# Attention scores by tiles of 32 rows, in four PSUM banks that self and cross attention share

### What is the reference?

```python
# self attention
h = (x - mu) / jnp.sqrt(var + EPS_LN) * ln_w + ln_b
qkv = (h @ qkv_w.T + qkv_b).reshape(B, N, 3, NUM_HEADS, HEAD_DIM)
q, k, v = (jnp.transpose(qkv[:, :, i], (0, 2, 1, 3)) for i in range(3))
q = q / jnp.maximum(jnp.linalg.norm(q, axis=-1, keepdims=True), EPS_NORM)
k = k / jnp.maximum(jnp.linalg.norm(k, axis=-1, keepdims=True), EPS_NORM)
attn = jax.nn.softmax(jnp.einsum('bhqd,bhkd->bhqk', q, k) * HEAD_DIM ** 0.5, axis=-1)
out = jnp.einsum('bhqk,bhkd->bhqd', attn, v)
x = _layernorm(x + (x + merge(out) @ out_w.T + out_b))
# cross attention
scores = jnp.einsum('bhqd,bhkd->bhqk', Q, K) / jnp.sqrt(dk)
scores = jnp.where(causal, scores, -jnp.inf); scores = jnp.where(pad, scores, -jnp.inf)
out = jnp.einsum('bhqk,bhkd->bhqd', jax.nn.softmax(scores, axis=-1), V)
x = _layernorm(x + merge(out) @ Wo.T)
```

### What does the change do?

The scores of all 16 heads are made in one stage, for self as for cross attention, on tiles of 32 array rows: tile j writes bank j of the shared four-bank tensor `ps_scores`, two heads from each chunk (`place_of` says where each head lies). The masked operand has two heads' columns per chunk instead of four. The softmax works on groups of two banks. Self scores wait until the cross probabilities have left the banks, cross scores until the self exponentials have (`BEHIND` says of which row). Everything else of a row goes through a single bank for each attention, so the projection to queries and keys and that to values are now two stages (`qk`, `v`). `S` is one buffer per group instead of one per row parity. The stage orders of all engines are new.

```diff
-HALF_P = P // 2
+TILE_HEADS = QUADRANT // HD
+BEHIND = 1
-        q_diag = two("q_diag", [P, DC, HALF_HEADS, P])
+        q_diag = two("q_diag", [P, DC, TILE_HEADS, P])
-        k_diag = two("k_diag", [P, DC, HALF_HEADS, P])
+        k_diag = two("k_diag", [P, DC, TILE_HEADS, P])
-        S = two("S", [P, HPC, P])
-        minus_max = two("minus_max", [P, HPC])
+        S = [sb(f"S{g}", [P, HPC, P]) for g in range(2)]
+        minus_max = two("minus_max", [P, 2, HPC])
-        ps_self = [attention.enter_context(nc.psum_tensor(f"ps_self{s}", [P, 2, BANK], F32)) for s in range(2)]
-        ps_cross = [attention.enter_context(nc.psum_tensor(f"ps_cross{s}", [P, 2, BANK], F32)) for s in range(2)]
+        ps_scores = attention.enter_context(nc.psum_tensor("ps_scores", [P, PER_TILE, BANK], F32))
+        ps_self = [attention.enter_context(nc.psum_tensor(f"ps_self{s}", [P, BANK], F32)) for s in range(2)]
+        ps_cross = [attention.enter_context(nc.psum_tensor(f"ps_cross{s}", [P, BANK], F32)) for s in range(2)]
+        def place_of(h):
+            c, at = divmod(h, HPC)
+            j, k = divmod(at, TILE_HEADS)
+            return j // 2, (j % 2) * HALF_HEADS + c * TILE_HEADS + k
+
+        def group_of_banks(g):
+            return ps_scores[:, 2 * g:2 * g + 2, :].rearrange("p b (h q) -> p (b h) q", q=P)
...
-            def diag(to, ps, bank, c, ready):
-                dve.tensor_tensor(to[:, c], ps[:, bank, c * P:(c + 1) * P].unsqueeze(1).broadcast_to([P, HALF_HEADS, P]),
-                                  headmask[:, :].unsqueeze(2).broadcast_to([P, HALF_HEADS, P]), ALU.mult).then_inc(ready[c], 1)
+            def diag(to, ps, c, ready):
+                dve.tensor_tensor(to[:, c], ps[:, c * P:(c + 1) * P].unsqueeze(1).broadcast_to([P, TILE_HEADS, P]),
+                                  headmask[:, :].unsqueeze(2).broadcast_to([P, TILE_HEADS, P]), ALU.mult).then_inc(ready[c], 1)
...
-            ORDER = (("self rstd", 0), ("cross out", 5), ("self norms", 1), ("self twice", 1), ("cross x1", 3),
-                     ("self out", 2))
+            ORDER = (("cross out", 4), ("self norms", 1), ("self out", 2), ("self twice", 0), ("self rstd", -1),
+                     ("cross x1", 3))
...
                 elif stage in ("exp0", "exp1"):
-                    c = int(stage[-1])
-                    act.wait_ge(max_ready[c], r + 1)
+                    g = int(stage[-1])
+                    if again or s == 1:
+                        act.wait_ge(PT_ps[g], r)
+                    act.wait_ge(max_ready[g], r + 1)
                     for h in range(HPC):
-                        b, at = divmod(h, HPC // 2)
-                        a = act.activation(S[s][:, h, :], ps[:, b, at * P:(at + 1) * P], ACT.Exp, bias=minus_max[s][:, h:h + 1])
-                    a.then_inc(P_ready[c], 1)
+                        a = act.activation(S[g][:, h, :], group_of_banks(g)[:, h, :], ACT.Exp, bias=minus_max[s][:, g, h:h + 1])
+                    a.then_inc(P_ready[g], 1)
...
-            ORDER = (("self x1_T", 3), ("self rows_T", 1), ("self scores1", 2), ("weights0", 0), ("cross exp1", 4),
-                     ("cross x2_T", 5), ("self sums", 2), ("weights1", 0), ("cross probs1", 4), ("cross v", 3),
-                     ("cross sums", 4), ("cross q", 3), ("self o_T", 2), ("cross o_T", 4), ("self units_T", 1),
-                     ("cross exp0", 3), ("self scores0", 1), ("cross probs0", 3))
+            ORDER = (("cross o_T", 4), ("self sums", 2), ("cross q", 3), ("weights1", 0), ("weights0", 0), ("cross x2_T", 4),
+                     ("self o_T", 2), ("cross exp1", 3), ("cross exp0", 3), ("cross probs1", 3), ("self x1_T", 2),
+                     ("cross probs0", 3), ("self units_T", 1), ("cross sums", 3), ("self rows_T", 0), ("cross v", 2),
+                     ("self exp1", 1), ("self exp0", 1))
...
-            ORDER = (("self row", 0), ("cross out", 5), ("piece0", 0), ("cross scores1", 4), ("cross norm", 5), ("piece1", 0),
-                     ("weights0", 0), ("self qkv", 1), ("self squares", 1), ("piece2", 0), ("cross gate", 5),
-                     ("cross probs1", 4), ("self xhat", 0), ("self sums_T", 2), ("piece3", 0), ("weights1", 0),
-                     ("cross k", 3), ("piece4", 0), ("cross sums_T", 4), ("self units", 1), ("cross scores0", 3),
-                     ("piece5", 0), ("self units_T", 1), ("self out", 2), ("piece6", 0), ("self norm", 2),
-                     ("cross probs0", 3))
+            ORDER = (("piece0", 0), ("cross out", 4), ("self sums_T", 2), ("piece1", 0), ("cross norm", 4),
+                     ("cross scores1", 3), ("cross scores0", 3), ("piece2", 0), ("cross gate", 4), ("self v", 1),
+                     ("self out", 2), ("piece3", 0), ("self units", 1), ("self norm", 2), ("self xhat", 0),
+                     ("cross probs1", 3), ("self units_T", 1), ("piece4", 0), ("cross probs0", 3), ("cross k", 2),
+                     ("weights1", 0), ("piece5", 0), ("self row", -1), ("cross sums_T", 3), ("weights0", 0), ("piece6", 0),
+                     ("self qk", 0), ("self squares", 0))
...
-            def scores(ps, fixed, diag, c, ready, masked=False):
-                for half in range(2):
-                    rows = slice(half * HALF_P, (half + 1) * HALF_P)
-                    m = pe.matmul(ps[:, half, :], fixed[rows, c, :], diag[rows, c].rearrange("p h t -> p (h t)"),
-                                  start=not masked, stop=True)
+            def scores(fixed, diag, ready, masked=False):
+                for c in range(DC):
+                    for j in range(PER_TILE):
+                        rows = slice(j * QUADRANT, (j + 1) * QUADRANT)
+                        m = pe.matmul(ps_scores[:, j, c * DIM:(c + 1) * DIM], fixed[rows, c, :], diag[rows, c].rearrange("p h t -> p (h t)"),
+                                      start=not masked, stop=not masked or c == DC - 1)
                 m.then_inc(ready, 1)
...
-                elif stage == "qkv":
+                elif stage == "qk":
...
-                    project(ps[:, 0, :], hT[s], w_qkv[:, :, 0:2 * DIM])
-                    project(ps[:, 1, 0:DIM], hT[s], w_qkv[:, :, 2 * DIM:], qkv_ps)
+                    project(ps[:, :], hT[s], w_qkv[:, :, 0:2 * DIM], qk_ps)
+                elif stage == "v":
+                    pe.wait_ge(qk_added, r + 1)
+                    project(ps[:, 0:DIM], hT[s], w_qkv[:, :, 2 * DIM:], v_ps)
...
-            ORDER = (("self rows_T", 1), ("cross scores1", 4), ("self qkv", 1), ("self sums", 2), ("cross x2_T", 5),
-                     ("cross probs1", 4), ("cross gate", 5), ("self sums_T", 2), ("cross kv", 3), ("cross sums", 4),
-                     ("cross q", 3), ("cross sums_T", 4), ("cross scores0", 3), ("self o_T", 2), ("cross o_T", 4),
-                     ("self units_T", 1), ("self out", 2), ("cross out", 4), ("self scores0", 1), ("cross probs0", 3),
-                     ("self x1_T", 2), ("self scores1", 1))
+            ORDER = (("cross o_T", 4), ("self sums", 2), ("cross out", 4), ("self sums_T", 2), ("cross scores", 3),
+                     ("cross x2_T", 4), ("self o_T", 2), ("self v", 1), ("cross gate", 4), ("self out", 2), ("cross kv", 2),
+                     ("cross probs1", 3), ("self units_T", 1), ("self x1_T", 2), ("cross probs0", 3), ("self rows_T", 0),
+                     ("cross sums", 3), ("self scores", 1), ("cross sums_T", 3), ("self qk", 0), ("cross q", 2))
```

More of the change, by code:

```diff
@@ L280, in decoder @@
         hT_ps, hT_ready = sem("hT_ps"), sem("hT_ready")
-        qkv_ps, squares_ready, units_ready, qkn_ready = map(sem, ("qkv_ps", "squares_ready", "units_ready", "qkn_ready"))
+        qk_ps, qk_added, v_ps, v1_ready = map(sem, ("qk_ps", "qk_added", "v_ps", "v1_ready"))
+        squares_ready, units_ready, qkn_ready = map(sem, ("squares_ready", "units_ready", "qkn_ready"))
         qkT_ps, kT_ready = sem("qkT_ps"), sem("kT_ready")
         q_diag_ready = [sem(f"q_diag_ready{c}") for c in range(DC)]
-        s1_ps = [sem(f"s1_ps{c}") for c in range(DC)]
+        s1_ps, s2_ps = sem("s1_ps"), sem("s2_ps")
         E_ready = [sem(f"E_ready{c}") for c in range(DC)]
@@ L291, in decoder @@
         k_diag_ready = [sem(f"k_diag_ready{c}") for c in range(DC)]
-        s2_ps = [sem(f"s2_ps{c}") for c in range(DC)]
         max_ready = [sem(f"max_ready{c}") for c in range(DC)]
@@ L401, in step @@
                             stage_of(what, i, s, 2 * i + s, not isinstance(t, int) or i > 0)
-            for t in range(peel):
+            for t in range(min(behind for what, behind in order) // 2, peel):
                 step(t)
@@ L817, in _, with chunks @@
             act.wait_ge(norms_in, 16 * len(NORM_LOADS))
-            def chunks(ps, bank, at=0):
-                return ps[:, bank, at:at + DIM].rearrange("p (c t) -> p c t", c=DC)
+            def chunks(ps, at=0):
+                return ps[:, at:at + DIM].rearrange("p (c t) -> p c t", c=DC)
             def copy(to, of, wait, ready, r):
```

(103 more changed lines are left out.)

76 lines of the change are left out of this document (41 added, 35 removed).

### What did one profiled run look like?

One profiled execution on the slowest core, in us unless ns is written; L12 is line 12 of the kernel. 1 busy time (PEld: TensorE's weight loads), 2 busy tenths in 40 slices (PEclk: granted clock), 3 DMA queues, 4 the chain that ended last, 5 costly groups with the idle time before them and its releaser, 6 DMA issues.

```text
span 1467.8 us, 31853 instructions
## 1 busy us (share of the span) xinstructions
PE 1301.2 (89%) x10688; PEld 977.3 (67%) x10689; DVE 1019.4 (69%) x2123; ACT 696.8 (47%) x1601; POOL 476.5 (32%) x439
## 2 busy tenths in 40 slices
PE   4588999999999999999769687999999999999860
PEld 1355565666566666666448576889899899897650
DVE  4799888888888888885457454666666666665766
ACT  1254566666666666665324332444444444443332
POOL 4434434443454434442005551111121121111222
PEclk7899999999999999999869898999999999999985
DMA  5656333443334333430086861111111111110357
GB/s 184 178 167 178 106 101 98 132 129 109 117 121 132 120 100 98 132 109 12 8 301 232 273 199 61 47 48 44 50 41 44 44 47 44 50 38 27 122 161 230
DMA packets 105217, 162.75 MB, mean 111 GB/s; under 512 B 10301, under 2 KB 84542, under 8 KB 104896
## 3 DMA queue, kind: packets, MB, share of 16 engines
q1 hardware_dynamic: 93984, 128.27, 28.9%
q0 software_dynamic: 6816, 16.86, 3.2%
q10 hardware_dynamic: 4352, 16.78, 3.2%
HBM read 102.47 MB, written 61.23 MB: 112 GB/s over the span
## 4 chain that ended last, share of the span: by engine, by line
PE 46%; issue 22%; DVE 9%; POOLq 8%; POOL 7%; DMA 5%; DVEq 2%; ACT 1%; SPq 0%; ACTq 0%
PE up_psum L1631 16%; PE down_psum L1638 15%; POOLq L714 7%; PE ps_cross L1456 3%; PE ps_self L1456 2%; POOL xs_dram L778 2%; POOL rstd L697 2%; PE xT_psum L1615 2%; DMA xs<-x_dram 2%; PE ps_self L1483 1%; PE ps_cross L1483 1%; DVE piece_max L1144 1%; PE ps_cross L1565 1%; DMA xs_dram<-x_ring,row_of 1%; DVE minus_max L1091 1%
## 5 line engine op out<-in xcount | busy, mean ns | idle before, releaser
L942 ACT ACTIVATE hid<-up_psum,b_now,unscale 128x256 f32<-128x256 f32 x440 | 224.6, 561 | 353.8 <-PE up_psum L1631 320.5
L1638 PE MATMUL down_psum<-w,hid_parts 128*128 x1872 | 255.3, 273 | 0.0
L1631 PE MATMUL up_psum<-xsT,w 128*128 128x256 f16 x1872 | 255.3, 273 | 0.0
L704 POOL TENSOR_TENSOR qk_rn<-qk_ss,minus_half 128x32 f32<-128x32 f32 x32 | 173.8, 5432 | 188.7 <-DVE qk_ss L1060 188.7
L790 POOL DMA_INDIRECT y_dram<-ys,row_of x78 | 77.9, 999 | 377.2 <-DVE ys L1384 374.1
L1638 PEld LDWEIGHTS down_psum<-w,hid_parts 128*128 128x128 f16 x1872 | 183.2, 98 | 21.2
L1631 PEld LDWEIGHTS up_psum<-xsT,w 128*128 x1872 | 183.2, 98 | 20.8
L1209 DVE TENSOR_SCALAR hid_parts<-hid,scale 128x512 f16<-128x512 f32 x220 | 108.9, 495 | 122.6 <-ACT hid L942 122.4
L1211 DVE SCALAR_TENSOR_TENSOR hid_parts<-hid,scale,hid_parts 128x512 f16<-128x512 f32 x220 | 167.7, 762 | 16.6
L866 ACT ACTIVATE S<-ps_cross,minus_max 128x128 f32<-128x128 f32 x512 | 139.2, 387 | 21.4 <-DVE minus_max L1091 21.3
L697 POOL TENSOR_TENSOR rstd<-mv,minus_half 128x1 f32<-128x1 f32 x96 | 54.8, 571 | 247.4 <-DVE mv L1010 247.3
(11 more groups left out here) (190 smaller groups left out, 2109.2 us busy)
## 6 DMA issues: line engine op xcount, KB each, us to landing
w_piece<-W SPq DMA_DIRECT2D x36, 512.0 KB, 3.9
w_piece<-W SPq DMA_DIRECT2D x48, 384.0 KB, 4.1
w_parts<-w_split SPq DMA_DIRECT2D x48, 384.0 KB, 3.3
w<-w_parts ACTq DMA_DIRECT2D x16, 1024.0 KB, 8.6
xs_dram<-empty SPq DMA_DIRECT2D x12, 903.0 KB, 5.8
xs<-xs_dram SPq DMA_DIRECT2D x39, 258.0 KB, 2.7
y_in<-y_dram SPq DMA_DIRECT2D x16, 512.0 KB, 6.3
x_in<-x SPq DMA_DIRECT2D x32, 128.0 KB, 2.1
```

The costliest lines, as they stand in the source:

```text
L704: pool.tensor_tensor(qk_rn[s][:, :], qk_ss[s][:, :], minus_half[:, :].broadcast_to([P, 2 * HEADS]), ALU.pow).then_inc(units_ready, 1)
L942: a = act.activation(hid[b % 2][:, at, :], up_psum[:, b, at * ROWS_OF:(at + 1) * ROWS_OF], ACT.Gelu, bias=b1_now[par][:, m:m + 1], scale=u ...
L1631: t = pe.matmul(up_psum[:, b, at:at + ROWS_OF], w1_of(e, a, c, m), xsT[par][:, x, c, :], start=(k == 0), stop=(k == len(products) - 1))
L1638: d = pe.matmul(down_psum[t][:, 0:DIM], hid_parts[par][:, h, m, t * P:(t + 1) * P], w2_of(e, a, m), start=(m == 0 and k == 0), stop=(m == ...
```

### What were the times without the change?

| | |
|---|---|
| time, median of 3 runs | 1471.96 us (1471.91 to 1472.14) |
| profiled execution: its own time, its span | 1469.5 us, 1467.8 us |
| TensorE busy in the span | 1301.2 us (89%) |
| VectorE busy in the span | 1019.4 us (69%) |
| ScalarE, GpSimd busy | 696.8 us (47%), 476.5 us (32%) |
| scores on TensorE, self attention, busy | 76.0 us |
| mean granted TensorE clock | 0.943 |

### What was expected?

TensorE was taken to bound the attention part. About 2.1 us less work per row, against 0.5 to 1 us more waiting, gave net about 1.35 us, over 32 rows 43 us: 1429 us, range 1402 to 1460 us.

### What happened to the run time?

Change in run time: -3.9%.

| | before | after |
|---|---|---|
| time, median | 1471.93 us (1470.76 to 1472.14) | 1414.39 us (1407.85 to 1416.82) |
| profiled execution: its own time, its span | 1469.5 us, 1467.8 us | 1407.85 us, 1406.1 us |
| TensorE busy in the span | 1301.2 us | 1206.8 us |
| VectorE busy in the span | 1019.4 us | 973.4 us |

The ratio is 0.961, with a 95% interval of 0.9578 to 0.9643: 57.5 us less. The profiled execution is the fastest of those after the change, at a granted clock of 0.958; others, at 0.948 to 0.952, took 1414 to 1418 us (the last, of 1418.3 us, is not among the four of the median). So its rows show a few us more gain than the median.

What follows compares the result with a forecast made beforehand.

Steps and rivals of the forecast that it cites:

- TensorE bounds the attention, so only its work or waits count.: Attention part: TensorE, busy 98.3 of 100 us, sets the pace; only less TensorE work or waiting per row shortens it.
- Two score calls of a row instead of four, 2.1 us less.: Scores on TensorE: 16 instructions of 256 columns per attention, four at once, leave two calls per row; about 2.1 us go.
- VectorE loses 1.1 us per row, which keeps it below TensorE, at some 87%.: Masked copies on VectorE: four per row fall from 0.68 to about 0.42 us each, leaving VectorE at some 87%.
- Sharing the four banks costs 13 of 17.7 us and fits, with 0.5 to 1 us more of waits.: Shared score banks: held about 13 us of a 17.7 us row; less slack makes TensorE wait 0.5 to 1 us more.
- The expert part stays as it is.: Expert part of the kernel: no change in its time was expected.

### Why was the prediction right, and where it was wrong?

The time fell from 1471.93 to 1414.39 us, against a forecast of 1429 us (1402 to 1460): faster, as forecast, by 57.5 instead of 43 us. The main cause is work taken off the two engines that a batch row passes through in turn: scores on tiles of 32 instead of 64 array rows, and with them masked copies of 256 instead of 512 columns. With both undone, and the shared banks and new orders kept, the kernel took 1459.85 us: 45.5 of the 57.5 us. The other 12 us come from the new arrangement, by a shorter fill.

- **"TensorE bounds the attention, so only its work or waits count."** Half right. Before, it was busy for 98.3 of 100 us at full clock. With wide tiles put back and cheap copies kept (half of the heads' scores are then left out) the kernel took 1439.4 us, 25 us more than the changed one. So TensorE's work counted, but it was not all: the 1.7 us per row that the wide tiles add would be 54 us over 32 rows.
- **"Two score calls of a row instead of four, 2.1 us less."** Right in size, and the tiles gave most of it. One call for all heads takes 1.07 us from its start to the next; a call for half of them took 1.06. With the new arrangement and wide tiles a call for all heads took 1.91 us, so 1.7 of the 2.1 us are the tiles' and 0.4 us come from the new arrangement, with one call where there were two. The Trainium skill, page "TensorEngine Tiling (Array Packing)", section "Key Properties", says that different tiles can load weights and multiply in parallel. The trace agrees: sixteen loads of 184 ns keep the loader busy for only 0.72 us, and sixteen products of 400 ns on average end within 1.15 us. TensorE's busy time per row fell by 2.7 us, from 20.3 to 17.6 (98.3% of 20.66, 91% of 19.3). The rest beyond 2.1 lies in other groups, such as the key projection, 0.89 instead of 0.97 to 1.00 us to the next start. It is not the tiles' either: with the new arrangement and wide tiles TensorE was already busy for 1.0 us less per row than before (19.3 us of 20.8), and the narrow tiles took off the other 1.7 us. Which part of the new arrangement shortened the other groups was not tried.
- **"VectorE loses 1.1 us per row, which keeps it below TensorE, at some 87%."** The 1.1 us were right (four copies of 415 instead of 682 ns), the share was not (80% measured), and the use made of it is the step that failed. The copies had no term in the sum, and they were worth more than the tiles: with copies of 512 columns put back alone the kernel took 1447.6 us, 33 us more. VectorE was still idle for 16 of 100 us in that kernel. But two masked copies stand in its queue ahead of its half of the probabilities, for which TensorE waits; this chain costs 0.45 us per row, of the 0.54 us that the two copies grew by. A second way went through the expert weights, whose pieces ScalarE splits: with wide copies it waited 3.9 instead of 3.2 us for a piece in the row looked at, TensorE 1.6 instead of 0.9 us for the copy of x2 queued behind, and the granted clock of the five us after this wait was 0.66. With that way closed, by loading the piece ahead of a large clearing, the wide copies cost 17 us instead of 33. What the tiles are worth with it closed was not measured, nor was VectorE's half of the probabilities put ahead of the masked copies in its queue.
- **"Sharing the four banks costs 13 of 17.7 us and fits, with 0.5 to 1 us more of waits."** It fits: the banks are held for 14.1 us of a row, of 13 forecast. The 17.7 us were too short; a row of 20.66 us less the forecast gain of 1.35 us is 19.3 us. The waits were mis-sized: TensorE idled 0.35 us per row before (1.7% of 20.66) and 1.7 us after (9% of 19.3), 1.4 us more. The work saved was also more than forecast, 2.7 instead of 2.1 us. That the net of a steady row, forecast at 1.35 us, was 1.36 us (20.66 to 19.3) is luck: two misses cancel. Part of these waits has nothing to do with banks: in every second row a clearing of 903 KB was issued ahead of a load of weights, ScalarE waited 3.2 us for the load, and TensorE up to 1.4 us in the steady stretch, and twice 2.4 us ahead of it, for the copy queued behind it. With the clearing issued behind the load the kernel took 1397.1 us, another 17 us less.
- **Not in the sum: the fill.** The new orders keep a row four stages behind the newest instead of five, and the first row finished 20.7 us earlier. Against this, a row over the whole attention part gained 1.13 us, less than in the steady stretch. Four of the first rows gained 0.9 us in all; there VectorE was busy for 91 of 100 us in both kernels, and TensorE for 86 and 80. In the two waits of 2.4 us and behind them some more was lost. The kernel with shared banks and wide tiles shows both: first row 17.5 us earlier, the other 31 rows 9.0 us slower than before, 12 us less in all.
- **"The expert part stays as it is."** Nearly. It took 712.6 us instead of 718.5 us in the profiled executions. In the other kernels' profiled executions, with the same text there, it took 714.7 to 719.3 us, and other executions of the changed kernel, at a granted clock of 0.948 to 0.952 instead of 0.958, took 6 to 10 us longer, so these 6 us are not put down to the change.

One more question stays open: whether narrow tiles alone, in the two banks that each attention had before, would have done as well. It was not tried, since two row tiles would write one bank at the same time. The Trainium skill, page "TensorEngine Tiling (Array Packing)", section "Gotcha 1: PSUM Pressure", states that different row tiles cannot access the same PSUM bank simultaneously; no run here shows it.

### What carries over to other kernels?

Where the busiest engine waits on a second one in every round, cheaper instructions of the second can pay as well, here with the second 80% busy: look at what stands in its queue ahead of the hand-over, not at its share. When a pipeline is tightened, waits that were not there before begin to count: look through the waits of the helper queues, and issue the transfer that somebody waits for ahead of the one that nobody does. A wait for two engines should be checked against the ends of both, because the row names only one.

### What did the runs show of the hardware?

A short wait of TensorE can cost more than itself. In the kernel with wide copies TensorE was idle for 1.62 us ahead of the gate product in a row, and the granted clock of the five us behind it was 0.66, so part of them ran at 1.2 instead of 2.4 GHz: the key projection took 1.91 instead of 1.05 us. Earlier in that row it had been idle for 1.05 and 0.35 us. Waits of 0.93 to 1.35 us at the same place in the changed kernel were followed by a projection of 1.05 us, at full clock, and two of 2.37 and 2.42 us by one of 1.92 us. No single length divides the two cases: in the kernel with wide copies two waits of 1.48 us were followed once by 1.05 us (333.69 us into the span) and once by 1.92 us (497.19 us).

The four-way overlap of 32-row tiles was nearly complete: 4,096 columns (16 records of 256) took 1.15 us, close to the rate of the 128*32 sums (32 records of 128 columns in 1.08 us).
